# Four graph layers on one core: the recurrent layer moved to follow the last softmax, in one program

**Trace summary.** The page is one execution under the profiler, slowest core; times in us unless marked ns, Lnnn a source line. Parts: engine busy times, 40 slices in busy tenths (PEclk is TensorE's granted clock), DMA queues, the critical chain, the costliest instruction groups (busy, mean ns, idle before and its releaser), DMA issues.

```text
span 705.9 us, 13197 instructions
## 1 busy us (share of the span) xinstructions
PE 660.1 (94%) x4380; PEld 430.2 (61%) x4380; DVE 601.6 (85%) x1360; ACT 524.4 (74%) x962; POOL 401.1 (57%) x357
## 2 busy tenths in 40 slices
PE   3899999999999999974899999999999999999995
PEld 2678888888888888752455555555555545545552
DVE  3777877777877777666699999999999999999996
ACT  2678888888888888723588888777787777777774
POOL 4656666666666666521255555555555555555554
PEclk9999999999999999985899999999999999999998
DMA  5111111111111100000333333333333334333332
GB/s 154 31 32 31 31 32 31 32 32 31 31 31 31 31 17 2 2 0 2 64 65 64 62 61 60 74 73 68 71 62 74 75 75 75 61 76 73 68 70 74
DMA packets 114690, 35.82 MB, mean 51 GB/s; under 512 B 87680, under 2 KB 114624, under 8 KB 114624
## 3 DMA queue, kind: packets, MB, share of 16 engines
q1 hardware_dynamic: 113424, 34.79, 23.0%
q10 hardware_dynamic: 1200, 0.20, 0.2%
HBM read 9.80 MB, written 4.19 MB: 20 GB/s over the span
## 4 chain that ended last, share of the span: by engine, by line
DVE 36%; issue 10%; PE 3%; POOL 2%; ACT 1%; DMA 0%; DVEq 0%; POOLq 0%; SPq 0%
DVE h_parts L1297 12%; DVE cand L1304 7%; DVE t_parts L1289 6%; DVE r L1308 5%; DVE new L1293 4%; PE psum L50 3%; POOL h0T L1264 2%; DVE out L1280 2%; DMA h_nodes<-h_parts 0%; DVE h_parts L1299 0%; DVEq L1307 0%; ACT cand L1241 0%; POOLq L1046 0%; ACT t_parts L1233 0%; PE psum L1193 0%
## 5 line engine op out<-in xcount | busy, mean ns | idle before, releaser
L50 PE MATMUL psum<-h_parts,gru_w 128*128 128x512 f16 x720 | 185.1, 382 | 6.3 <-DVE out L1280 3.9
L1264 POOL TENSOR_TENSOR h0T<-cand,zh 128x512 f32<-128x512 f32 x80 | 101.6, 1270 | 143.4 <-DVE cand L1304 143.4
L50 PE MATMUL psum<-t_parts,gru_w 128*128 128x512 f16 x720 | 181.5, 379 | 0.0
L50 PEld LDWEIGHTS psum<-h_parts,gru_w 128*128 128x128 f16 x720 | 69.8, 98 | 91.9 <-issue 10.8
L1258 POOL TENSOR_TENSOR zh<-z,h0T 128x512 f32<-128x512 f32 x80 | 101.7, 1271 | 25.8 <-ACT z L1236 25.8
L50 PEld LDWEIGHTS psum<-t_parts,gru_w 128*128 128x128 f16 x720 | 66.9, 98 | 66.4 <-DVE t_parts L1289 2.9
L1233 ACT CAST t_parts<-psum 128x512 f16<-128x512 f32 x80 | 46.8, 585 | 72.6 <-PE psum L50 72.6
L1297 DVE CAST h_parts<-h0T 128x512 f16<-128x512 f32 x80 | 90.1, 1126 | 4.9 <-PEq L380 4.8
L578 POOL TENSOR_TENSOR prob<-prob,row_max 128x512 f32<-128x512 f32 x64 | 68.7, 1086 | 20.0 <-DVE row_max L956 18.7
L1241 ACT ACTIVATE cand<-new,gates_b 128x512 f32<-128x512 f32 x80 | 65.0, 812 | 7.4 <-DVE new L1293 7.3
L1236 ACT ACTIVATE z<-psum,gates_b 128x512 f32<-128x512 f32 x80 | 62.2, 778 | 5.9 <-PE psum L50 0.9
(11 more groups left out here) (131 smaller groups left out, 1202.5 us busy)
## 6 DMA issues: line engine op xcount, KB each, us to landing
x_all<-in_x SPq DMA_DIRECT2D x16, 256.0 KB, 3.2
adj<-in_adj SPq DMA_DIRECT2D x16, 256.0 KB, 2.8
out_x<-out SPq DMA_DIRECT2D x16, 256.0 KB, 2.3
h_nodes<-h_parts SPq DMA_TRANSPOSE x80, 3.1
gw<-in_L_gnn_weight SPq DMA_DIRECT2D x1, 320.0 KB, 5.7
W<-in_L_gnn_W SPq DMA_DIRECT2D x2, 128.0 KB, 4.4
wi<-in_L_gnn_w_ih SPq DMA_DIRECT2D x1, 192.0 KB, 5.7
wh<-in_L_gnn_w_hh SPq DMA_DIRECT2D x1, 192.0 KB, 4.4
```

Of the source, the lines that this page charges most:

```text
L50: return nc.tensor.matmul(out, lhsT, rhs, start=start, stop=stop)
L1264: pool.tensor_tensor(state(now), by_graph(cand[now.s][:, :]), by_graph(zh[now.s][:, :]), ALU.add)\
```

**Timings so far.**

- median of 3 runs: 709.81 us (708.55 to 710.15)
- profiled execution, its own time: 708.05 us
- its span in the profile: 705.9 us
- TensorE busy: 660.1 us (94%)
- VectorE busy: 601.6 us (85%)
- ScalarE busy: 524.4 us (74%)
- GpSimd busy: 401.1 us (57%)
- chain that ended last: VectorE 36%, issue 10%, TensorE 3%, GpSimd 2%

**Task.**

```python
h = relu(layernorm(x)); x = x + attention(h, adj, W, a)         # 4 heads, softmax over neighbours
h = relu(layernorm(x)); x = x + relu(((1+eps)*h + adj@h)@W1 + b1)@W2 + b2
h = relu(layernorm(x)); x = x + adj@(h@W) + b
h = relu(layernorm(x))                                          # the state of the fourth layer
for l in range(5):
    agg = A^T @ (state @ weight[l])                             # A = (adj != 0)
    gi, gh = agg @ w_ih.T + b_ih, state @ w_hh.T + b_hh
    r, z = sigmoid(i_r + h_r), sigmoid(i_z + h_z)
    n = tanh(i_n + r * h_n)
    state = (1 - z) * n + z * state
x = x + state * nodemask
```

**Modification.** Both layers' engine programs now stand in one block. The first layers' slots stop after the slot that holds the last softmax; the rest of the last two groups (14 and 15) is called from inside the recurrent layer's slots as `remaining(j)`, j being the slot. The recurrent weights are prepared in slots 0 to 6 (copies from PSUM on ScalarE), but for the split, which is done at slot 16 and behind. The recurrent tiles `cand` and `new` are gone (`r` holds both), four first-layer tiles serve as `out`, and the eight PSUM banks are dealt out anew. The last groups' reciprocal square roots are a power on GpSimd, where they were a logarithm and an exponential on ScalarE.

```diff
         with ExitStack() as until_gru:
-            scores = ScoreWeights(nc, io, t, psum, until_gru)
-            gru = GruWeights(nc, io, t, psum, scores.ones, until_gru)
-            first_layers(nc, io, t, psum, gru, scores)
-        gru_layer(nc, io, t, psum)
+            first.early(until_gru)
+            gru = GruWeights(nc, io, t, psum, ctx, until_gru)
+            scores.allocate(psum, ctx, until_gru)
+        recurrent = gru_layer(nc, io, t, psum, first, gru, ctx)
+        layers = first_layers(nc, io, t, psum, first, gru, scores, recurrent, ctx)
+        block = ctx.enter_context(nc.Block())
...
+        @block.vector
+        def _(dve):
+            recurrent.vector(dve, layers.vector(dve))
...
-            for q in range(BACKS - 1):
-                one_slot(GROUPS // 2, q, GROUPS + q)
+        one_slot(GROUPS // 2, 0, GROUPS)
...
     (loads, now ahead of the first adj)
+        x_of(0, Group(0, 0, 0))
+        for out, in_, loaded in gru.first_loads:
+            sp.dma_start(out, in_).then_inc(loaded, 16)
+        adj_of(0, Group(0, 0, 0))
...
     (GpSimd)
+        def root(group, n):
+            wait_apart(var_ready[n], group.count)
+            pool.tensor_tensor(log_var[n][:, :], mean_var[n][:, :, 1], eps_tile[:, :], ALU.add)\
+                .then_inc(eps_added[n], 1)
+            pool.wait_ge(eps_added[n], 1 if n < 3 else group.number - LAST + 2)
+            pool.tensor_tensor(rstd[n][:, :], log_var[n][:, :], half_tile[:, :], ALU.pow).then_inc(rstd_ready[n], 1)
...
+        def remaining(j):
+            if j == 0:
+                add_self(last_group)
+                bias(before_last, 1, t["b3"])
+                root(last_group, 1)
+            if j == 1:
+                bias(last_group, 0, t["b2"])
+            if j == 3:
+                root(before_last, 3)
+                normalise(before_last, 3)
+            if j == 6:
+                root(last_group, 2)
+            if j == 9:
+                bias(last_group, 1, t["b3"])
+            if j == 13:
+                root(last_group, 3)
+                normalise(last_group, 3)
...
     (TensorE, first layers; the orders of slots 0 to 6)
+            if number == 0:
+                gru.turn(pe, 0)
+                score_weights.turn_max(pe)
+                gru.turn(pe, 1)
+                score_weights.spread_max(pe)
+                gru.turn(pe, 2)
+                gru.fuse(pe, 0)
...
+        def remaining(j):
+            if j == 1:
+                neighbours(before_last, 1, B_TURN, adjT[before_last.odd], adjT_ready,
+                           (h0T_kept, before_last.before(1)))
+            if j == 2:
+                out_1(before_last, B_TURN)
+            if j == 3:
+                neighbours(last_group, 0, B_SUM, adjT1[last_group.odd], adjT1_ready, (hid_ready[1], before_last))
+            if j == 4:
+                hidden(last_group, 1, B_SUM)
+                hidden(last_group, 0, B_TURN, (x_added[1], before_last))
+            if j == 5:
+                out_0(last_group)
+            if j == 8:
+                turn_y3(before_last)
+            if j == 11:
+                neighbours(last_group, 1, B_SUM, adjT[last_group.odd], adjT_ready, (hid_ready[1], last_group))
+            if j == 12:
+                out_1(last_group, B_SUM)
+            if j == 17:
+                turn_y3(last_group)
...
     (ScalarE)
+            if number == 0:
+                gru.keep(act, 0)
+                gru.keep(act, 1)
+                gru.keep(act, 2)
+                gru.keep_fused(act, 0)
...
     (VectorE, first layers: slot 16, and behind it)
+            if number == GROUPS:
+                gru.split_hi(dve)
...
+            if number == GROUPS:
+                recurrent.parts(dve, 0)
...
+            if number == GROUPS:
+                gru.split_lo(dve, GRU_STEPS, GRU_STEPS + 1)
...
+        moments(before_last, 2, x_added[0], before_last.count)
+        keep_probT(last_group, 3)
+        shift_of(before_last, 2)
+        divide(last_group)
+        add_attended(last_group)
+        recurrent.parts(dve, 1)
+        gru.split_lo(dve, 0, 1)
+        moments(last_group, 1, x_attended, last_group.count)
+
+        def remaining(j):
+            if j == 2:
+                shift_of(last_group, 1)
+                gru.split_lo(dve, 1, GRU_STEPS)
+            if j == 3:
+                add_out(before_last, 1, B_TURN)
+            if j == 4:
+                moments(before_last, 3, x_added[1], before_last.count)
+            if j == 6:
+                add_out(last_group, 0, B_TURN)
+            if j == 7:
+                moments(last_group, 2, x_added[0], last_group.count)
+            if j == 10:
+                shift_of(last_group, 2)
+            if j == 13:
+                add_out(last_group, 1, B_SUM)
+            if j == 14:
+                moments(last_group, 3, x_added[1], last_group.count)
...
     (recurrent layer)
-        R, Z, N, T = range(BANKS)
+    R, Z, N, T, BACK = [0, 0], [2, 3], [1, 1], [7, 4], 5
...
             if here:
-                    if two_before:
-                        pe.wait_ge(r_ready, two_before.count)
-                    gate(here.bank[R], 0, GRU_STEPS, hp[here.s], start=True)
-                    if two_before:
-                        pe.wait_ge(gated, two_before.count)
-                    if ended is not None:
-                        pe.wait_ge(out_ready, ended.count)
-                    gate(here.bank[N], 2, GRU_STEPS, hp[here.s], start=True, stop=True).then_inc(h_share, 1)
+                if one:
+                    pe.wait_ge(r_ready, one.count)
+                gate(here.R, 0, GRU_STEPS, hp[here.s], start=True)
+                if one:
+                    pe.wait_ge(gated, one.count)
+                gate(here.N, 2, GRU_STEPS, hp[here.s], start=True, stop=True).then_inc(h_share, 1)
```

More of the change, by code:

```diff
@@ L11 @@
+from collections import namedtuple
 from contextlib import ExitStack
@@ L206, in keep_fused, with turn @@
[L206 to L217, removed]
+    def turn(self, pe, lot):
+        gw, wi, wh, nm = self.gw, self.wi, self.wh, self.nm
+        if lot == 0:
+            pe.wait_ge(self.gw_loaded, 16)
+            bank, sources = self.P[:, 2, :], [gw[:, 0, :], gw[:, 1, :], gw[:, 2, :], gw[:, 3, :]]
+        elif lot == 1:
+            pe.wait_ge(self.wi_loaded, 16)
+            bank, sources = self.P[:, 3, :], [gw[:, 4, :], wi[:, 0, :], wi[:, 1, :], wi[:, 2, :]]
+        elif lot == 2:
+            pe.wait_ge(self.wh_loaded, 16)
+            bank, sources = self.bank, [wh[:, 0, :], wh[:, 1, :], wh[:, 2, :]]
+        else:
+            pe.wait_ge(self.loaded, self.all_loaded)
+            self.nc.tensor.transpose(self.bank[:, 0:GRAPHS], nm[:, :], self.t["ident"][0:64, 0:64])\
+                .then_inc(self.turned, 1)
+            return
+        for k, src in enumerate(sources):
+            last = self.nc.tensor.transpose(bank[:, k * 128:(k + 1) * 128], src, self.t["ident"][:, :])
+        last.then_inc(self.turned, 1)
@@ new lines, in keep @@
+    def keep(self, act, lot):
+        a, P, bank = self.nc.scalar, self.P, self.bank
+        act.wait_ge(self.turned, lot + 1)
+        if lot == 0:
+            last = a.copy(self.gwT[:, 0:4, :], P[:, 2, :].rearrange("p (l e) -> p l e", l=4))
+        elif lot == 1:
+            a.copy(self.gwT[:, 4, :], P[:, 3, 0:128])
+            last = a.copy(self.wiT[:, :], P[:, 3, 128:512])
+        elif lot == 2:
+            last = a.copy(self.gf[:, GRU_STEPS, :], bank[:, 0:384])
+        else:
+            last = a.copy(self.t["mask"][:, :], bank[:, 0:GRAPHS])
+        last.then_inc(self.kept, 1)
@@ new lines, in row_max, with all_rows_max @@
+    def row_max(self, dve, first, last):
+        dve.wait_ge(self.fused_kept, min(last, GRU_STEPS))
+        steps = slice(first, last)
+        self.nc.vector.tensor_reduce(self.tops[:, steps], self.gf[:, steps, :], AXIS.X, ALU.max,
+                                     apply_absolute_value=True).then_inc(self.maxed, 1)
+    def all_rows_max(self, dve):
+        dve.wait_ge(self.maxed, 3)
+        self.nc.vector.tensor_reduce(self.top[:, 0:1], self.tops[:, :], AXIS.X, ALU.max).then_inc(self.maxed, 1)
@@ L234, in spread_max, with biases @@
-        mm(self.nc, self.P[:, self.small_bank, 256:257], self.ones[:, :], self.top1[:, 0:1])\
+        pe.wait_ge(self.maxed, 6)
+        mm(self.nc, self.bank[:, 256:257], self.ones[:, :], self.top1[:, 0:1])\
             .then_inc(self.scale_step, 1)
-    def scale(self, dve):
+    def biases(self, dve):
         v, gb, bi, bh = self.nc.vector, self.t["gates_b"], self.bi, self.bh
[L239 to L243, removed]
-        dve.wait_ge(self.scale_step, 2)
[L245 to L249, removed]
@@ L251, in split, with max_bits @@
-    def split(self, dve):
+        dve.wait_ge(self.loaded, self.all_loaded)
+        v.tensor_copy(gb[:, B_IN:B_IN + 1], bi[:, 2:3])
+        v.tensor_tensor(gb[:, B_R:B_Z + 1], bi[:, 0:2], bh[:, 0:2], ALU.add).then_inc(self.link, 1)
```

(314 more changed lines are left out.)

1486 lines of the change are left out of this document (680 added, 806 removed).

**Effect.** The edit saved 3.2% of the run time.

The kernel now takes 686.56 us (median of 4 runs, 686.22 to 686.79) against 709.86 us before (median of 4, 708.55 to 710.15): the ratio is 0.9675, 95% interval 0.9658 to 0.9692, or 23.3 us less. The profiled execution took 686.79 us with a span of 684.7 us; the one before, 708.05 and 705.9 us, was 1.8 us under its kernel's median, so the two traces differ by 21.2 us and the medians by 2 us more.

A forecast was written before the change was run, and what follows sets the result against it. It took a chain of waits to bound the handover, and VectorE and TensorE both to limit the recurrent layer. Sum: -34 + 15 + 2 + 5 - 3 = -15 us, so 695 us, range 687 to 705.

The forecast's parts named there:

- the third stream's cast moves from 339.55 to about 305.5 us: Between the last softmax addition and the recurrent layer: starting the recurrent layer behind the last attention gains 34 us.
- early preparation costs 5 us more: First layers, slots 0 to 5: ScalarE copies and VectorE maxima for the recurrent weights stand in tight chains, some 5 us.
- the larger engine's share of each slot, 15 us, and 2 us of waits: Recurrent slots taking the last two groups' work: TensorE near 10 us, VectorE near 9; larger per slot about 15, waits 2.
- The premise, that both engines were full: Recurrent layer before the change: VectorE busy 98% and TensorE 99%, about 4.35 us a slot, so both are the limit.
- a bank of its own for the transposes back: Recurrent layer: one bank for the transposes back takes a small wait from twelve slots, 3 us less.
- The way to the other side: 80 recurrent slots: N product waits for the previous slot's gating, 0.25 us each (20 us), about 715 us; slower: chance 0.06.

**Why the direction was right and the size too small.**

The main cause: between the last softmax and the recurrent layer two chains of dependent steps ran side by side, the preparation of the recurrent weights and the second and third layer of the last two groups (their "rest"), with every engine partly idle: TensorE was busy 25.0 of the 41.1 us and VectorE 24.9. The change takes both out of the way. From the last softmax addition to the third recurrent stream's first cast (the handover) it was 41.1 us, and is 4.9. That pays for all the rest: 709.86 us became 686.56. Neither part does it alone. With the weights prepared early but the last groups' rest done ahead of the recurrent slots the kernel took 707.96 us (a handover of 40.1 us); with the rest between the recurrent slots but the preparation behind the last softmax, 702.86 us (21.1 us). Against the 709.19 us of the kernel before, measured beside them, they win 1.2 and 6.3 us singly. The two parts were undone in the new kernel and not added to the old one: the old kernel with its preparation alone moved was not measured.

- **Forecast: the third stream's cast moves from 339.55 to about 305.5 us, and early preparation costs 5 us more.** That makes 310.5; measured 306.57, 4.0 us better. The handover was nearly right (4.5 us forecast, 4.9 measured). The last softmax addition was to come 7.5 us late in all: 2.5 for the last slot ahead of it, with the high split (of the recurrent weights into their upper float16 part) and two casts, and 5 for the preparation in the first ones. It came 3.2 us late. Two groups earlier it was 2.85 late (266.68 us against 263.83), so the last stretch, forecast at 2.5, added 0.4, though the high split stands in it, priced at 2.28 us from the trace before and 1.41 now. The 5 us for the first slots came from no row, and were at most 2.85: 2.6 of these stand already at the first group's addition (32.37 us against 29.75). How much of it is the preparation is open, as kernels with the same first slots had their last addition anywhere from 300.09 to 302.24 us; with no preparation in them it fell at 298.91.
- **Forecast: the rest of the last two groups costs the larger engine's share of each slot, 15 us, and 2 us of waits.** This is the step that failed most: the 16 slots that hold the work take 11.8 us more (82.1 against 70.3). With the work left out the kernel took 672.44 us, and the same slots were 11.7 us shorter. The premise, that both engines were full, is wrong for VectorE. Its 98% before contain waits. In the kernel before the cast to float16 takes 1.23 us in most slots, and ends 0.28 us behind the GpSimd product that runs beside it:

```profile
490.23 1.27 POOL L1258 TENSOR_TENSOR zh<-z,h0T 128x512 f32<-128x512 f32 x1
```

```profile
490.55 1.23 DVE L1297 CAST h_parts<-h0T 128x512 f16<-128x512 f32 x1
```

  So it is with all 65 of the 80 casts that took 1.2 us or more: each ends 0.28 or 0.29 us behind such a product. Where extra work moves the two apart the same cast takes 0.41 or 0.42 us, as in the changed kernel:

```profile
317.75 0.41 DVE L1435 CAST h_parts<-h0T 128x512 f16<-128x512 f32 x1
```

  So VectorE had up to 0.8 us to spare in a slot of 4.33, and part of its added work went there. Against the kernel without the work the new statistics, additions and shifts take 6.8 us in the 16 slots, the 16 casts together 6.4 less (12.0 against 18.4) and two other instructions of each slot 3.6 more: VectorE was busy only 4.3 us more in all, and idle 7.4 more. The 1.81 us of low split, which the forecast had counted too, cost nothing that the slots show: with the split but without the rest they take 70.4 us, as before. What is paid is TensorE's own addition, 8.7 us, and 3 us of its waits. The Trainium skill, page "SBUF — State Buffer", section "SBUF: two separate sides", says that GpSimd and VectorE (in a two-port mode, or with two inputs in SBUF) share a pair of ports under a lock that one instruction holds to its end while the other is blocked. For the large products the trace agrees, with 1.23 us beside one and 0.42 us without; which mode the cast ran in, no run shows. Beside GpSimd's power over 128x4 numbers it shows no block: the power is recorded from 343.08 to 344.10 us in the changed kernel, and the cast that began at 343.56 took 0.41 us.
- **Forecast: a bank of its own for the transposes back wins 3 us.** The wait did go down, but by less. In the slot behind the one with the last group's output VectorE had 0.26 us of idle time before and has 0.15 now:

```profile
683.86 0.69 DVE L1289 TENSOR_TENSOR t_parts<-psum,t_parts 128x512 f16<-128x512 f32 x1 [0.26 <-ACT t_parts L1233]
```

```profile
662.09 0.69 DVE L1577 TENSOR_TENSOR t_parts<-psum,t_parts 128x512 f16<-128x512 f32 x1 [0.15 <-ACT t_parts L1522]
```

  The twelve slots of this kind went from 4.09 us to 3.96, 1.5 us together, and the plain slots, 0.02 us longer, take more than half of it back. The 61 slots behind the interleaved ones take 0.6 us less, and the end behind them 0.6 us more: nothing in sum.
- **The way to the other side, 0.25 us in each slot for the shared R and N banks (715 us), did not come.** A plain slot takes 4.35 us where it took 4.33.

By the trace the forecast of -15 us was short by 4.0 us up to the third cast (4.3 in the first layers, less 0.4 in the handover) and by 5.2 in the interleaved slots, and too high by 3 for the bank, which offset a part of the others: -21.2 us. The remaining 2 us of the measured 23.3 are the difference between the profiled executions and their kernels' medians, 1.8 of it before the change. The time fell 0.44 us under the lower end of the range, 687 us. Where the gain lies was forecast rightly; the two costs set against it, 5 and 17 us, were both taken too high.

TensorE's clock was not in the forecast, and is part of what the handover cost. With the weights prepared early and the rest done ahead of the recurrent slots TensorE was busy 19.4 of 35.4 us, the granted clock was 0.50 of full speed (1.2 GHz), and passes of 1.06 us took 2.07. With 65 float16 products that nobody reads added in TensorE's waits the granted clock was 0.95, the handover 6.7 us shorter, and the kernel took 703.65 us in place of 707.96. The Trainium skill, page "TensorE: Matmul & The Clock Gate", section "What's actually happening", says that the gate follows how busy TensorE has lately been; this agrees. How much of the clock's share lies in the 41.1 us of the kernel before was not measured by itself: its granted clock there was 0.67.

**What to carry to other kernels.**

Where a handover holds two chains side by side, shortening one can show little; price the change by what remains when both are gone, and expect the parts tried singly to win far less than the whole (1.2 and 6.3 us here, 23.3 together). Before calling an engine full, compare one instruction's duration in different surroundings: a cast that takes 0.42 us in one slot and 1.23 in the next is waiting, and work put beside it can be free. Price work that moves out of an idle stretch into full slots by what it adds to the engine that is really full, and by new waits: here TensorE's 8.7 us and 3 us.

**What the runs showed of the hardware.**

- Two program blocks in place of one cost 4.5 us with the same order of work (712.47 against 707.96 us); 0.8 us of it lies ahead of the boundary in the traces. The boundary held back the first node transpose, for which TensorE then waited 4.38 us, though its input had been ready for over 30 us.
- A reciprocal square root as a power on GpSimd takes 1.02 us for 128x4 numbers, with 0.20 us for the addition before it; ScalarE's logarithm and exponential took 0.33 and 0.21 us. On a chain without slack this adds some 0.7 us each time, an estimate from these durations.
- The first layers of the same program ran up to 2.2 us apart in different kernels: the last softmax addition fell at 301.64 us in the changed kernel, and at 300.09, 300.38, 301.18 and 302.24 us in four others with the same work ahead of it. Each is a single execution; whether the kernel or the execution makes the difference is open, and a difference of that size between two single traces is not to be explained by the change.
